# An LSTM on eight cores: fine steps that feed back fp16 differences, in two alternating sets of gate banks

## The edit

The high part of h is no longer that of this step. `h_hat` keeps an fp16 h for every place; a fine step takes h_hat of the last sweep and feeds back `delta`, the fp16 difference between its own full h and h_hat. The two products of h_hat (with wh_hi and wh_lo) then need nothing of this step, and are put behind the injection of the next step; only delta with wh_hi comes when h is ready. From step 24 on, steps alternate between PSUM banks 0 to 2 and 3 to 5. ScalarE renews h_hat one step later (not in the last sweep). GpSimd's product for the full h of block 0 goes to VectorE, the order of two operations in VectorE's step is changed, and the final comparison also asks that the largest delta is small. Step 20, the first fine one, takes h_hat without a delta. Coarse steps write their h to h_hat.

```diff
+DELTA_LIMIT = 2.0 ** -10 * H_SCALE
+DELTA_CHUNK = 4
...
+        h_hat = sb("h_hat", [P, SEG_LEN, BLOCKS, ROWS + COLS], F16)
+        delta = sb("delta", [P, SEG_LEN, BLOCKS, ROWS + COLS], F16)
...
+for s in MAIN[ALL_FULL:]:
+    s.bank_set = (s.t - ALL_FULL) % 2
...
-            return psum[:, bank, 0:3 * COLS]
+            return psum[:, s.bank_set * GATE_BANKS + bank, 0:3 * COLS]
...
 # GpSimd
-                    if s.fine:
-                        pool.wait_ge(s_tanh_c[0], s.t + 1)
-                        nc.gpsimd.tensor_tensor(h_of[:, 0], sig_o[:, 0], tanh_c[:, 0], ALU.mult).then_inc(s_h[0], 1)
...
 # ScalarE
+            def renew(s):
+                for m in range(BLOCKS):
+                    act.wait_ge(s_h[m], s.h_count)
+                nc.scalar.activation(h_hat[:, s.place, :, ROWS:ROWS + COLS], h_f32[s.sweep % 2][:, s.place], ACT.Copy,
+                                     scale=H_SCALE).then_inc(s_hat, 1)
...
+                    if t > 1 and t <= len(MAIN) and MAIN[t - 1].hat_count:
+                        renew(MAIN[t - 1])
...
 # TensorE, inject(s)
+                if s.kind == DELTA_STEP and MAIN[s.t - 1].hat_needed:
+                    pe.wait_ge(s_hat, MAIN[s.t - 1].hat_needed)
+                last_user = s.t - 2 if ALL_FULL + 2 <= s.t < len(MAIN) else s.t - 1
                 for bank, regions in enumerate((*R_IFG, R_O)):
-                    pe.wait_ge(s_sig_o if regions is R_O else s_tanh_g[bank], s.t)
+                    if s.t != ALL_FULL + 1:
+                        pe.wait_ge(s_sig_o if regions is R_O else s_tanh_g[bank], last_user + 1)
...
+                    if s.kind == DELTA_STEP:
+                        for k in range(BLOCKS):
+                            for weights in (wh_hi, wh_lo):
+                                gates(s, bank, k, weights, h_hat[:, (s.place - 1) % SEG_LEN])
...
+            def recur(s, bank, k):
+                if s.kind == DELTA_STEP:
+                    return gates(s, bank, k, wh_hi, delta[:, (s.place - 1) % SEG_LEN])
+                done = gates(s, bank, k, wh_hi, h_hat[:, (s.place - 1) % SEG_LEN])
+                return done if s.coarse else gates(s, bank, k, wh_lo, h_hat[:, (s.place - 1) % SEG_LEN])
...
 # TensorE, run(steps)
+                    pe.wait_ge(s_hi[0], t)
+                    recur(s, IFG0, 0)
+                    recur(s, IFG1, 0)
+                    pe.wait_ge(s_hi[1], t)
+                    recur(s, IFG0, 1).then_inc(s_ifg[0], 1)
+                    recur(s, IFG1, 1).then_inc(s_ifg[1], 1)
+                    recur(s, O, 0)
+                    recur(s, O, 1).then_inc(s_o, 1)
...
+                    if s is not MAIN[-1]:
+                        inject(MAIN[t + 1])
...
 # VectorE
+            def delta_h(s, m):
+                dve.wait_ge(s_h[m], s.h_count)
+                nc.vector.scalar_tensor_tensor(own(delta[:, s.place], m), h_f32[s.sweep % 2][:, s.place, m], H_SCALE,
+                                               own(h_hat[:, s.place], m), ALU.mult, ALU.subtract).then_inc(s_hi[m], 1)
+            def largest_delta(s):
+                chunk = s.place // DELTA_CHUNK
+                for m in range(BLOCKS):
+                    dve.wait_ge(s_hi[m], s.t + 1)
+                nc.vector.tensor_reduce(delta_max[:, chunk:chunk + 1],
+                                        delta[:, chunk * DELTA_CHUNK:s.place + 1].rearrange("p l m c -> p (l m c)"),
+                                        AX_X, ALU.max, apply_absolute_value=True).then_inc(s_delta_max, 1)
...
                     forget(1)
-                    if s.coarse:
-                        enter(1)
-                        next_c(0)
-                    else:
-                        next_c(0)
-                        enter(1)
+                    enter(1)
+                    next_c(0)
                     next_c(1)
...
+                    if s.fresh:
+                        fresh_h(s, 0)
+                        fresh_h(s, 1)
+                    else:
+                        full_h(s, 0)
+                        full_h(s, 1)
+                        if s.hat_needed:
+                            dve.wait_ge(s_hat, s.hat_needed)
+                        delta_h(s, 0)
+                        delta_h(s, 1)
+                    if s.last and (s.place % DELTA_CHUNK == DELTA_CHUNK - 1 or s.place == SEG_LEN - 2):
+                        largest_delta(s)
...
 # VectorE, the final comparison
+            full_h(end, 0)
             full_h(end, 1)
...
+            dve.wait_ge(s_delta_max, DELTA_CHUNKS)
+            nc.vector.tensor_scalar(agrees[:, -DELTA_CHUNKS:], delta_max[:, :], DELTA_LIMIT, None, ALU.is_le).then_inc(s_check, 1)
```

More of the change, by code:

```diff
@@ L56, with __init__ @@
 TOLERANCE = 2.0 ** -19
+DELTA_LIMIT = 2.0 ** -10 * H_SCALE
+DELTA_CHUNK = 4
+DELTA_CHUNKS = SEG_LEN // DELTA_CHUNK
 PLAN = [(HALF, SEG_LEN), (0, 3 * SEG_LEN // 4), (0, 0), (0, 0)]
 GENERAL = [(0, 0)] * SEGMENTS
+COARSE_STEP, DIRECT_STEP, DELTA_STEP, GENERAL_STEP = range(4)
 class Step:
-    def __init__(self, t, sweep, place, coarse, opens, last):
+    def __init__(self, t, sweep, place, kind, opens, last):
         self.t, self.sweep, self.place = t, sweep, place
-        self.coarse = coarse
+        self.kind = kind
+        self.coarse = kind == COARSE_STEP
@@ L70, in __init__ @@
         self.opens = opens
-        self.fine = not coarse
         self.last = last
-def steps_of(plan, t0, sweep0):
-    flat = [(n, place) for n, (first, _) in enumerate(plan) for place in range(first, SEG_LEN)]
-    steps = [Step(t0 + at, sweep0 + n, place, place < plan[n][1], place == plan[n][0] and sweep0 + n > 0, n == len(plan) - 1)
-             for at, (n, place) in enumerate(flat)]
+        self.fresh = False
+        self.h_count = 0
+        self.hat_count = 0
+        self.hat_needed = 0
@@ new lines, in __init__, with steps_of @@
+        self.bank_set = 0
+def steps_of(plan, t0, sweep0, general):
+    flat = [(n, place) for n, (first, _) in enumerate(plan) for place in range(first, SEG_LEN)]
+    steps = []
+    for at, (n, place) in enumerate(flat):
+        kind = GENERAL_STEP if general else COARSE_STEP if place < plan[n][1] else DELTA_STEP
+        if kind == DELTA_STEP and steps[-1].coarse:
+            kind = DIRECT_STEP
+        steps.append(Step(t0 + at, sweep0 + n, place, kind, place == plan[n][0] and sweep0 + n > 0, n == len(plan) - 1))
@@ L79, in steps_of @@
     for step, after in zip(steps, steps[1:]):
-        step.fine = step.fine or not after.coarse
+        step.fresh = after.kind in (COARSE_STEP, DIRECT_STEP)
     return steps
-MAIN = steps_of(PLAN, 0, 0)
-REST = steps_of(GENERAL, len(MAIN), len(PLAN))
-FIRST_FINE = next(s.t for s in MAIN if s.fine)
+MAIN = steps_of(PLAN, 0, 0, False)
+REST = steps_of(GENERAL, len(MAIN), len(PLAN), True)
+ALL_FULL = next(s.t for s in MAIN if not s.coarse and s.place < HALF)
+for s in MAIN[ALL_FULL:]:
+    s.bank_set = (s.t - ALL_FULL) % 2
@@ L89 @@
+LAST_SWEEP = len(PLAN) - 1
+EXACT = [s for s in MAIN + REST if not s.fresh]
+for number, s in enumerate(EXACT):
+    s.h_count = number + 1
+HATS = [s for s in MAIN if not s.fresh and s.sweep < LAST_SWEEP]
+for number, s in enumerate(HATS):
+    s.hat_count = number + 1
+for s in MAIN:
+    s.hat_needed = max([u.hat_count for u in HATS if u.place == s.place and u.sweep < s.sweep], default=0)
 FULL_FROM = {next(s.t for s in MAIN if not s.coarse): REGIONS,
              next(s.t for s in MAIN if not s.coarse and s.place < HALF): 2 * REGIONS}
-LAST_SWEEP = len(PLAN) - 1
@@ L193, in lstm_residual @@
         apart = sb("apart", [P, 2, BLOCKS, COLS - ROWS])
-        agrees = sb("agrees", [P, 2, BLOCKS, COLS - ROWS])
+        delta_max = sb("delta_max", [P, DELTA_CHUNKS])
+        agrees = sb("agrees", [P, 2 * BLOCKS * (COLS - ROWS) + DELTA_CHUNKS])
         below = sb("below", [P, 2, BLOCKS, COLS - ROWS])
@@ L237, in lstm_residual @@
         s_c = [sem(f"c{m}_ready") for m in range(BLOCKS)]
-        s_hi = [sem(f"h_hi{m}_ready") for m in range(BLOCKS)]
+        s_hi = [sem(f"h_or_delta{m}_ready") for m in range(BLOCKS)]
+        s_hat = sem("h_hat_renewed")
         s_h = [sem(f"h_f32_{m}_ready") for m in range(BLOCKS)]
@@ L243, in lstm_residual @@
         s_stored = sem("y_stored")
+        s_delta_max = sem("largest_delta_ready")
         s_check = sem("comparison_steps")
@@ L253, in own, with agrees_of, gate_psum @@
             return tile[:, m, ROWS:ROWS + COLS]
-        def gate_psum(bank):
-            return psum[:, bank, 0:3 * COLS]
+        def agrees_of(part):
+            size = BLOCKS * (COLS - ROWS)
+            return agrees[:, part * size:(part + 1) * size].rearrange("p (m c) -> p m c", m=BLOCKS)
+        def gate_psum(s, bank):
+            return psum[:, s.bank_set * GATE_BANKS + bank, 0:3 * COLS]
         def tile_psum(tile):
@@ L341, in run @@
                 for s in steps:
-                    number = s.t - FIRST_FINE + 1
                     h_of = h_f32[s.sweep % 2][:, s.place]
-                    if s.fine:
```

(122 more changed lines are left out.)

5 lines of the change are left out of this document (removed).

## The program it belongs to

```python
# x [32, 256, 256], h0 [32, 256], Wx and Wh [256, 1024], b [1024], all float32
xW = jnp.einsum('ntd,dg->ntg', x, Wx) + b
def step(carry, xw_t):
    prev_h, prev_c = carry
    a = xw_t + prev_h @ Wh
    i = jax.nn.sigmoid(a[:, :H])
    f = jax.nn.sigmoid(a[:, H:2 * H])
    o = jax.nn.sigmoid(a[:, 2 * H:3 * H])
    g = jnp.tanh(a[:, 3 * H:])
    next_c = f * prev_c + i * g
    next_h = o * jnp.tanh(next_c)
    return ((next_h, next_c), next_h)
_, hs = jax.lax.scan(step, (h0, zeros), jnp.swapaxes(xW, 0, 1))
return x + jnp.swapaxes(hs, 0, 1)
```

## The kernel as it stood

| | |
|---|---|
| time, median of 3 (lowest to highest) | 173.55 us (173.31 to 173.76) |
| profiled execution: its own time, its span | 173.8 us, 172.0 us |
| span of the cores | 168.2 to 172.0 us |
| TensorE matmul, weight load busy | 152.5 us (89%), 126.4 us (74%) |
| VectorE, ScalarE, GpSimd busy | 121.5 us (71%), 95.0 us (55%), 28.8 us (17%) |
| chain that ended last: TensorE, VectorE, issue, ScalarE | 52%, 33%, 7%, 7% |
| matmuls of h_hi with wh_hi, h_hi with wh_lo, h_lo with wh_hi | 880, 576, 576 |

### Its profile

The page is one execution under the profiler, slowest core; times in us unless marked ns, Lnnn a source line. Parts: engine busy times, 40 slices in busy tenths (PEclk is TensorE's granted clock), DMA queues, the critical chain, the costliest instruction groups (busy, mean ns, idle before and its releaser), DMA issues.

```text
span 172.0 us, 6622 instructions; the slowest of 8 cores (168.2 to 172.0 us)
## 1 busy us (share of the span) xinstructions
PE 152.5 (89%) x2572; PEld 126.4 (74%) x2574; DVE 121.5 (71%) x617; ACT 95.0 (55%) x428; POOL 28.8 (17%) x70
## 2 busy tenths in 40 slices
PE   6189969899999999999999999999999999999980
PEld 2035536567787777899889898898888988889870
DVE  1159579998998877779676766767667676666765
ACT  3020958777778767565465454654546546364550
POOL 1154140000000000010110101101132232322222
PEclk9999999999999999999999999999999999999998
DMA  3897000000000000000000000000000010100110
GB/s 71 197 247 236 17 6 4 0 4 0 4 0 2 4 0 6 0 4 6 0 4 4 0 6 4 0 4 6 4 2 4 4 61 4 63 4 4 61 50 15
DMA packets 2486, 4.76 MB, mean 28 GB/s; under 512 B 528, under 2 KB 1040, under 8 KB 2448
## 3 DMA queue, kind: packets, MB, share of 16 engines
q1 hardware_dynamic: 2448, 4.27, 9.2%
HBM read 3.22 MB, written 1.05 MB: 25 GB/s over the span
## 4 chain that ended last, share of the span: by engine, by line
PE 52%; DVE 33%; issue 7%; ACT 7%; DVEq 0%
PE psum L566 25%; PE psum L495 16%; DVE prod L710 8%; DVE c L716 8%; DVE prod L705 7%; PE psum L488 6%; ACT sig_if L426 6%; DVE h_hi L683 4%; PE psum L558 3%; DVE xw_coarse L657 2%; ACT tanh_c L435 1%; PE psum L519 1%; DVE xw_lo L678 1%; DVE x_lo L662 1%; DVE h_lo L692 1%
## 5 line engine op out<-in xcount | busy, mean ns | idle before, releaser
L566 PE MATMUL psum<-h_hi,wh_hi 128*128 128x64 f16 x880 | 56.2, 193 | 7.0 <-DVE h_hi L683 6.9
L426 ACT ACTIVATE sig_if<-psum 128x128 f32<-128x128 f32 x110 | 30.9, 281 | 42.4 <-PE psum L566 42.1
L566 PEld LDWEIGHTS psum<-h_hi,wh_hi 128*128 128x128 f16 x880 | 41.1, 97 | 12.7 <-DVE h_hi L683 12.5
L566 PE MATMUL psum<-h_hi,wh_lo 128*128 128x64 f16 x576 | 46.4, 192 | 0.0
L705 DVE TENSOR_TENSOR prod<-sig_if,c 128x64 f32<-128x64 f32 x110 | 24.7, 224 | 26.3 <-ACT sig_if L426 26.2
L566 PE MATMUL psum<-h_lo,wh_hi 128*128 128x64 f16 x576 | 36.4, 194 | 0.1
L435 ACT ACTIVATE tanh_c<-c 128x64 f32<-128x64 f32 x110 | 26.1, 254 | 16.0 <-DVE c L716 7.8
L346 POOL TENSOR_TENSOR h_f<-sig_o,tanh_c 128x64 f32<-128x64 f32 x37 | 13.3, 360 | 116.3 <-ACT tanh_c L435 116.3
L566 PEld LDWEIGHTS psum<-h_hi,wh_lo 128*128 128x128 f16 x576 | 31.5, 97 | 0.0
L558 PE MATMUL psum<-xw_hi,eye_scaled 128*128 128x192 f32 (+1 forms) x108 | 29.8, 309 | 0.0
L683 DVE SCALAR_TENSOR_TENSOR h_hi<-sig_o,tanh_c 128x64 f16<-128x64 f32 x108 | 22.9, 226 | 9.5 <-ACT tanh_c L435 9.5
(11 more groups left out here) (80 smaller groups left out, 167.0 us busy)
## 6 DMA issues: line engine op xcount, KB each, us to landing
wx_raw<-Wx SPq DMA_DIRECT2D x2, 512.0 KB, 8.1
x_sb<-x SPq DMA_DIRECT2D x2, 512.0 KB, 8.7
wh_raw<-Wh SPq DMA_DIRECT2D x4, 256.0 KB, 8.7
y<-y_sb SPq DMA_DIRECT2D x3, 256.0 KB, 2.5
y<-y_sb SPq DMA_DIRECT2D x1, 128.0 KB, 2.2
y<-y_sb SPq DMA_DIRECT2D x2, 64.0 KB, 1.7
eye_sb<-eye SPq DMA_DIRECT2D x1, 64.0 KB, 7.7
bias_sb<-bias SPq DMA_DIRECT2D x1, 4.0 KB, 8.1
```

The costliest lines, as they stand in the source:

```text
L426: nc.scalar.activation(sig_if[:, m].rearrange("p f c -> p (f c)"), gate_psum(m)[:, 0:2 * COLS], ACT.Sigmoid, scale=unscale).then_inc(s_sig ...
L566: done = nc.tensor.matmul(gate_psum(bank)[:, at * COLS:(at + 1) * COLS], weights[:, k, r], state[:, k, start:start + COLS], start=False, s ...
```

## Timing with the edit

The kernel now needs 3.5% less time.

The changed kernel takes 167.53 us (median of 4 runs, 166.78 to 167.88) against 173.56 us before: ratio 0.9647, 95% interval 0.9609 to 0.9685, 6.0 us less. The profiled execution took 167.88 us, its span is 166.1 us (slowest of 8 cores, 162.7 to 166.1). TensorE is as busy as before in share, 149.8 us or 90%; the granted clock is 1.00 of 2.4 GHz in the late sweeps of both.

The account below looks back on a forecast made before the run. The chain through ScalarE and VectorE was taken to bound each late step, not TensorE's 2.49 us: 31 steps save 6.5 us, the first fine step 0.4, reductions and comparison cost 0.7, giving 167.3 us, range 165.2 to 169.8.

Parts of the forecast that it names:

- The mechanism: Late fine steps: 32 matmuls and the injection move into time when the chain is elsewhere; 9 matmuls precede the first sigmoid.
- The step of 2.45 us: Late fine steps: next first sigmoid about 2.45 us after the last, 0.21 us less than 2.66.
- the second c 0.12 us earlier: VectorE, product of block 1 before new c of block 0: second h starts at 1.55 instead of 1.67 us.
- The claim that all 31 steps gain 0.21 us: Fine steps of the late sweeps: each 0.21 us below 2.66, 6.5 us in all.
- the start of the two differences at VectorE's usual pace: VectorE after the second h: differences start at 1.69 and 1.83 us, at a pace of 0.14 us.
- TensorE's own work: TensorE in a late fine step: at most 2.49 us; as the step time it would still give 5.3 us gain.
- The small terms: First fine step of sweep 1 gains some 0.4 us, next three nothing; reductions and longer final comparison cost about 0.7 us.
- The first fine step: Sweep 1, its first fine step: a gain of some 0.4 us.
- the three after it: Sweep 1, three fine steps after the first, with one bank set: no gain.
- The reductions of the largest difference and the longer final comparison: Largest-difference reductions and the final comparison: together a cost of about 0.7 us.
- The way to slower: Old terms and injection outlast the chain by 0.3 us, VectorE tail 0.1 us longer: step 2.75 us, kernel about 177 us.

## Review

### Why the prediction was right, and where its terms were off

The kernel went from 173.56 to 167.53 us (ratio 0.9647, interval 0.9609 to 0.9685), and 167.3 us was predicted. The mechanism was the predicted one; that the total is only 0.2 us off is in part luck, as the last terms below show.

**The main cause** is that the 31 steps of the last two sweeps became shorter, from 2.66 us to 2.45 us in 12 of them and 2.50 us in 19, which is 5.6 us. Only 9 matmuls instead of 27 stand between the new h and the first sigmoid, which took 0.47 instead of 1.10 us; 0.41 to 0.47 us of that are lost again on VectorE, because the first h comes 0.14 us later and the difference is one more operation between h and TensorE (0.56 to 0.61 instead of 0.28 us). It needs both halves of the change. With differences fed back but one set of banks the kernel took 176.18 us, 1.3% more than before: the 32 matmuls of a step with the old h_hat stand ahead of the new difference, and cannot start until ScalarE has read the banks, so that TensorE reaches the differences late (0.28 us after they are due, in a step of sweep 2) and the step takes 2.73 to 2.79 us. With two sets of banks and no differences it took 173.59 us, the same as before, because TensorE then only waits longer for h (0.28 instead of 0.17 us). The Trainium skill, in "Perfetto Trace Analysis", section "Matmuls", advises rotating matmul groups through PSUM banks so that their reading overlaps the next group's matmuls; these runs show when that pays here. The injection alone fits between the reading of the banks and the next h, and a second set gives nothing; with the 32 matmuls of h_hat behind it, it no longer fits, and the second set is worth about 8.6 us (176.18 to 167.53). What it is worth that VectorE took over GpSimd's product for the full h was not tried by itself.

**The step of 2.45 us.** The prediction added it up from rows of the kernel before: the second h 1.55 us after the sigmoid, the differences one behind the other at VectorE's pace of 0.14 us, 0.28 us to TensorE, nine matmuls. The first 12 steps took 2.45 us, with the differences on TensorE 1.97 us after the sigmoid, as counted. The part that had put the second c 0.12 us earlier by VectorE's new order was right: with the old order of two operations (the new c of block 0 ahead of the product of block 1) put back into the changed kernel the steps were 2.56 to 2.58 us and the kernel took 170.27 us. The order is good only here, where both differences stand behind the second h. In the kernel before, where TensorE starts on the first h, the new order alone made the steps 0.04 us longer (174.75 us).

**The claim that all 31 steps gain 0.21 us** was wrong for 19 of them, which gain 0.16. The step that failed is the start of the two differences at VectorE's usual pace: from the first step whose difference also waits for the renewed h_hat, it starts 0.33 us behind h instead of 0.29, though h_hat has long been ready. With VectorE's wait taken out the steps were 2.45 us nearly throughout and the kernel took 166.53 us; with the wait moved to the head of the step it took 167.75 us, and 0.06 us appeared there. The Trainium skill says in "Perfetto Trace Analysis", section "Identifying Dependency Chains", that an instruction waiting on several engines may get separate wait instructions ahead of it. The trace agrees: a wait instruction of 0.02 us stands on VectorE between h and its difference in each of the 19 steps and in none of the 12. On the chain it cost 0.04 to 0.06 us.

**TensorE's own work**, put at 2.49 us at most in a step, was a bound, and not the limit: behind the last matmul of h_hat TensorE still stood idle until the differences came.

**The small terms** were off and cancelled. The first fine step was to gain 0.4 us and the three after it nothing. It gained 0.33 (3.53 to 3.20), but the next lost 0.35 (3.17 to 3.52). The last products of xW still fill TensorE there: it works from the first of these two steps into the next without a pause in both kernels (5.10 of 5.10 us busy before, 4.80 of 4.80 after), so that matmuls moved from one step into the other only move the time; the first differences were due at 73.97 us and went out at 75.04. Up to step 24 the change costs 0.10 us. The reductions of the largest difference and the longer final comparison were to cost 0.7 us; the reductions run in VectorE's idle time and add 0.01 to 0.02 us to a step, and from the last o sigmoid to the end it is 4.90 us against 4.96. Not foreseen at all were 0.8 us from four steps of the kernel before that were 0.1 to 0.4 us longer than the rest and have no counterpart after, and 0.4 us by which step 1 of the slowest core starts later. Together: 0.95 us of missing gain in the 19 steps, 0.5 us at the first fine steps and the 0.4 us at step 1, against 0.8 us from the longer steps and 0.8 us at the end.

**The way to slower**, matmuls of h_hat and an injection that outlast the chain by 0.3 us, is real but did not happen with two sets of banks; with one set it did, by 0.28 us.

### What to carry to other kernels

A recurrence is shortened by taking work out of the stretch between the new state and the next nonlinearity, even if the amount of work stays the same; but work that is moved ahead needs a place to go early, here a second set of banks, and without that place it is a loss. Where the engine has no idle time to take it, moving work from one step to the next gains nothing: the first two fine steps together took 6.70 us before and 6.72 after. When operations on the chain are added or turned round, count again which of two parallel inputs ends last: the order of two operations gained 2.7 us in one kernel (170.27 to 167.53) and lost half a per cent in the other. A wait that is always satisfied was not free on the chain (167.53 us with it, 166.53 without), and one that the order of another engine already covers can go.

### What was not expected of the hardware

An additional wait ahead of an operation of VectorE, on a semaphore that was long satisfied, made it start 0.04 to 0.06 us later whenever it stood on the chain: 0.33 instead of 0.29 us between h and its difference, 0.37 instead of 0.31 us between a sigmoid and the first product. The trace shows that one of the operation's waits then stands ahead of it as an instruction of its own, of 0.02 us where all was ready. With VectorE's old order the wait cost nothing (steps of 2.56 to 2.57 us with and without it): there the second h starts late, the wait instruction runs 0.01 us after its start instead of 0.12, and the difference starts 0.14 us behind that h, as without the wait. TensorE shows something alike: with one set of banks its injection came 0.45 us after the sigmoid, and 0.54 us in the steps in which it also waits for h_hat and a wait instruction of 0.05 us stands ahead of it; that was not tried by itself.

Four steps of the kernel before are longer by 0.13, 0.12, 0.12 and 0.42 us, on all eight cores and in the same steps of the variant with two sets of banks. One of them, the second of 0.12 us, is the step that opens the last sweep. There, and only there, VectorE also waits for a copy of the c of the sweep before: the trace has a wait instruction of 0.02 us ahead of each new c, and the second c starts 0.63 instead of 0.51 us after the o sigmoid. With the new order alone the second c starts only 0.05 us later there and h as usual, and that step was a usual one. For the other three it is open why VectorE is late.
